# First pair's stacks spread by TensorE from their parts, value bias added by VectorE, and the start of a linear-attention kernel reordered

## The edit

For pair 0, `load_first` becomes three accumulating matmuls for each operand and half, which spread 16 rows of each part over the 128 rows of a stack by a constant 0/1 matrix; a copy on ScalarE (keys) or VectorE (queries) brings the stack from PSUM to SBUF. The second half of the queries of pair 0 goes through the scratch tensor as the other pairs do, and is written later, in `attend_a`. The value bias, before a matmul of one row of ones, is now added by VectorE on the way from PSUM, which takes the place of ScalarE's copy. The PSUM banks of the start are dealt out anew; the 9 later loads of `wo` are issued before the second half's keys are written; `begin` holds more turns (PE 4, DVE 4, POOL 4, ACT 2), in another order; and in `attend_a` the weight loads come behind the fifth and sixth replicated rows instead of the third and fourth.

```diff
@@ -243,16 +243,14 @@
     GROUPS = ((1, 2), (2, 4), (4, PAIRS))
-    DIRECT = 2 * PARTS
     def __init__(self, nc, ctx, scratch):
         self.scratch = scratch
         self.stack = ctx.enter_context(nc.sbuf_tensor("qk_st", [P, 2, PAIRS, SEQ], BF16))
         self.rq = ctx.enter_context(nc.sbuf_tensor("rq_rep", [P, 2, BLK], F32))
-        self.first_loaded, self.k1_first_loaded = (ctx.enter_context(nc.semaphore(n))
-                                                   for n in ("first_loaded", "k1_first_loaded"))
+        self.spread_ps, self.k_first, self.q_first = (ctx.enter_context(nc.semaphore(n))
+                                                      for n in ("spread_ps", "k_first", "q_first"))
         self.loaded = [ctx.enter_context(nc.semaphore(f"group_loaded{i}")) for i in range(len(self.GROUPS))]
         self.q1_loaded = ctx.enter_context(nc.semaphore("q1_loaded"))
         self.rq_loaded = [ctx.enter_context(nc.semaphore(f"rq_loaded{s}")) for s in range(2)]
@@ -264,18 +262,10 @@
         self.written = [[ctx.enter_context(nc.semaphore(f"{name}_written{g}")) for g in range(2)]
                         for name in ("q", "k")]
-    def load_first(self, sp, a, u, groups, loaded):
-        for p in groups:
-            first, terms = p * PARTS, min(PARTS, self.TERMS - p * PARTS)
-            for head in range(2):
-                elements = slice(head * HD, (head + 1) * HD)
-                rows = head * TERM_ROWS + first * HD
-                if a == 1:
-                    src = self.parts[elements, u, 1, 0:terms, :]
-                else:
-                    src = bc(self.parts[elements, u, 0, p, :], 1, [HD, terms, BLK])
-                sp.dma_start(self.stack[rows:rows + terms * HD, a, 0, u * BLK:(u + 1) * BLK], src).then_inc(loaded, 16)
+    def load_first(self, pe, nc, out, a, g, p):
+        nc.tensor.matmul(out, self.spread[:, a * PARTS + p, :], self.parts[0:self.PAIR_ROWS, g, a, p, :],
+                         start=p == 0, stop=p == PARTS - 1).then_inc(self.spread_ps, 1)
     def write_q(self, sp, g, rows):
@@ -364,15 +354,14 @@
         stacks = self.stacks
         if n == 0:
-            pe.wait_ge(stacks.first_loaded, 16 * 2 * stacks.DIRECT)
-            if j >= BT:
-                pe.wait_ge(stacks.k1_first_loaded, 16 * stacks.DIRECT)
+            pe.wait_ge(stacks.q_first, 1)
+            pe.wait_ge(stacks.k_first, j // BT + 1)
         for group, loaded in zip(stacks.GROUPS, stacks.loaded):
             if n == group[0]:
                 pe.wait_ge(loaded, 16 * 3)
         if n == PAIRS:
-            pe.wait_ge(stacks.q1_loaded, 16 * (1 + stacks.DIRECT))
+            pe.wait_ge(stacks.q1_loaded, 16 * 2)
         for a in range(2):
             rows = slice(a * TERM_ROWS, (a + 1) * TERM_ROWS)
             last = self.nc.tensor.matmul(out[a], self.k_st[rows, hp, j * P:(j + 1) * P],
@@ -405,7 +394,7 @@
         if j == 0:
             if n == 0:
-                pe.wait_ge(self.v_ready, 1)
+                pe.wait_ge(self.v_ready, BLOCKS)
             else:
                 pe.wait_ge(self.gq_ready, n)
@@ -557,11 +546,12 @@
-BEGIN_TURNS = {"act": 1, "dve": 2, "pool": 2, "pe": 1}
-def begin(nc, block, semaphore, x_dram, w_qkv, b_qk, b_v, ident_in, perm_in, cos_in, sin_in, cosT_in, sinT_in, x, ident,
-          eps, att):
+BEGIN_TURNS = {"act": 2, "dve": 4, "pool": 4, "pe": 4}
+def begin(nc, block, semaphore, x_dram, w_qkv, b_qk, b_v, ident_in, perm_in, pick_in, cos_in, sin_in, cosT_in, sinT_in,
+          x, ident, eps, att):
@@ -579,7 +569,8 @@
         w = sb("w", [P, 3 * D])
         perm = sb("perm", [P, P])
         bias_qk = sb("bias_qk", [P, 2])
-        bias_v = sb("bias_v", [1, D])
+        bias_v = sb("bias_v", [P, D])
+        stacks.spread = sb("spread", [stacks.PAIR_ROWS, 2 * PARTS, P], BF16)
         cos = sb("cos", [P, SEQ_TILES, HD])
         sin = sb("sin", [P, SEQ_TILES, HD])
@@ -594,14 +585,14 @@
         k_cos, k_sin = sb("k_cos", [P, BT, D]), sb("k_sin", [P, BT, D])
         q_cos, q_sin = sb("q_cos", [P, BLK]), sb("q_sin", [P, BLK])
         parts, rqT = stacks.parts, stacks.rqT
-        ones = sb("ones", [1, P])
         idle = sb("idle", [P, BLK], BF16)
         ps_x = att.ps_g
         ps_qk = {(0, K): att.ps_l[:, 0, :], (0, Q): att.ps_l[:, 1, :], (1, K): att.ps_g[:], (1, Q): att.ps_first[:, 2, :]}
-        ps_v = [bank.rearrange("p (t d) -> p t d", d=D) for bank in (att.ps_g[:], att.ps_first[:, 2, :])]
+        ps_v = [bank.rearrange("p (t d) -> p t d", d=D) for bank in (att.ps_first[:, 1, :], att.ps_g[:])]
         ps_k = att.ps_y[:].rearrange("p (t d) -> p t d", d=D)
-        ps_swapped = [att.ps_first[:, 1, :], att.ps_y[:]]
+        ps_swapped = [att.ps_g[:], att.ps_y[:]]
+        ps_rows = {(0, K): att.ps_l[:, 0, :], (0, Q): att.ps_l[:, 1, :], (1, K): att.ps_first[:, 2, :]}
         x_loaded = [sem(f"x_loaded{g}") for g in range(BLOCKS)]
         w_loaded, rest_loaded, set_up, idle_set = sem("w_loaded"), sem("rest_loaded"), sem("set_up"), sem("idle_set")
@@ -612,7 +603,7 @@
         v_ps, swapped_ps, k_ps = sem("v_ps"), sem("swapped_ps"), sem("k_ps")
         k_products, q_cos_ready = sem("k_products"), sem("q_cos_ready")
         v_ready, rk_ready, q_sin_ready = att.v_ready, att.rk_ready, att.q_sin_ready
-        W_LOADS, REST_LOADS = 3, 6
+        W_LOADS, REST_LOADS = 3, 7
         def add_rotated(eng, ops, g):
@@ -620,6 +611,11 @@
             ops.tensor_tensor(att.rk[:, :, g * BT:(g + 1) * BT, :].rearrange("p h t f -> p t h f"),
                               k_cos[:].rearrange("p t (h f) -> p t h f", f=2 * HD),
                               k_sin[:].rearrange("p t (h f) -> p t h f", f=2 * HD), ALU.add).then_inc(rk_ready, 1)
+        def copy_rows(eng, copy, a, g, spread, copied):
+            eng.wait_ge(stacks.spread_ps, spread)
+            copy(stacks.stack[:, a, 0, g * BLK:(g + 1) * BLK], ps_rows[g, a]).then_inc(copied, 1)
         @block.sync
         def _(sp):
@@ -633,52 +629,41 @@
                 sp.dma_start(dst, src).then_inc(w_loaded, 16)
             load_x(1)
             per_head = lambda table: bc(table, 0, [HEADS, HD, SEQ])
-            for dst, src in ((bias_v[:], b_v.unsqueeze(0)), (perm[:], perm_in), (cos[:], cos_in), (sin[:], sin_in),
+            for dst, src in ((stacks.spread[:], pick_in[0:stacks.PAIR_ROWS, ROUTED + 1:, :]),
+                             (bias_v[:], row_to_all(b_v)), (perm[:], perm_in), (cos[:], cos_in), (sin[:], sin_in),
                              (cosT[:], per_head(cosT_in)), (sinT[:], per_head(sinT_in))):
                 sp.dma_start(dst, src).then_inc(rest_loaded, 16)
             for dst, src in att.wo_loads[0:EARLY_LOADS]:
                 sp.dma_start(dst, src).then_inc(att.wo_loaded, 16)
-            for p in range(2):
-                sp.wait_ge((part0_ready, part1_ready)[p], 2)
-                stacks.load_first(sp, Q, 0, (p,), stacks.first_loaded)
             sp.wait_ge(part2_ready, 1)
-            stacks.load_first(sp, K, 0, range(PARTS), stacks.first_loaded)
+            stacks.write_k(sp, 0, stacks.REST)
             sp.wait_ge(part2_ready, 2)
-            stacks.load_first(sp, Q, 0, (2,), stacks.first_loaded)
-            stacks.write_k(sp, 0, stacks.REST)
             stacks.write_q(sp, 0, stacks.REST)
-            sp.wait_ge(part2_ready, 3)
-            stacks.load_first(sp, K, 1, range(PARTS), stacks.k1_first_loaded)
-            stacks.write_k(sp, 1, stacks.REST)
+            for dst, src in att.wo_loads[EARLY_LOADS:]:
+                sp.dma_start(dst, src).then_inc(att.wo_loaded, 16)
             stacks.wait_written(sp, K, 0)
             stacks.wait_written(sp, Q, 0)
-            for group, loaded in zip(stacks.GROUPS[0:2], stacks.loaded):
-                for a in WHICH:
-                    stacks.load(sp, a, group, 0, loaded)
-                if group == stacks.GROUPS[0]:
-                    stacks.wait_written(sp, K, 1)
-                stacks.load(sp, K, group, 1, loaded)
+            for a in WHICH:
+                stacks.load(sp, a, stacks.GROUPS[0], 0, stacks.loaded[0])
+            sp.wait_ge(part2_ready, 3)
+            stacks.write_k(sp, 1, stacks.REST)
+            stacks.wait_written(sp, K, 1)
+            stacks.load(sp, K, stacks.GROUPS[0], 1, stacks.loaded[0])
             sp.wait_ge(rqT_ready, 1)
             for n in range(2):
                 stacks.load_rq(sp, n)
-            for dst, src in att.wo_loads[EARLY_LOADS:]:
-                sp.dma_start(dst, src).then_inc(att.wo_loaded, 16)
-            for a, u in ((K, 0), (Q, 0), (K, 1)):
-                stacks.load(sp, a, stacks.GROUPS[2], u, stacks.loaded[2])
-            sp.wait_ge(part2_ready, 4)
-            stacks.load_first(sp, Q, 1, range(PARTS), stacks.q1_loaded)
-            stacks.write_q(sp, 1, stacks.REST)
+            for group, loaded in zip(stacks.GROUPS[1:], stacks.loaded[1:]):
+                for a, u in ((K, 0), (Q, 0), (K, 1)):
+                    stacks.load(sp, a, group, u, loaded)
         @block.vector
```

(164 more changed lines are left out.)

## What the kernel has to compute

```python
def _L0_attn_a_ref(x, w_qkv, b_qkv, w_out, b_out):      # x: 4 x 1024 x 128, H = 16 heads of hd = 8
    qkv = x @ w_qkv + b_qkv
    q, k, v = jnp.split(qkv, 3, axis=-1)
    q, k, v = (to_heads(q), to_heads(k), to_heads(v))
    q = jax.nn.elu(q) + 1
    k = jax.nn.elu(k) + 1
    rot_q = apply_rope(q)
    rot_k = apply_rope(k)
    attn_num = jnp.einsum('bhid,bhjd->bhij', rot_q, rot_k)
    attn_denom = jnp.einsum('bhid,bhjd->bhij', q, k)
    attn_weights = attn_num / attn_denom
    out = jnp.einsum('bhij,bhjd->bhid', attn_weights, v)
    out = out.transpose(0, 2, 1, 3).reshape(B, N, D)
    return out @ w_out + b_out

x = x + _L0_attn_a_ref(_layernorm(x, axis=-1), ...)
x = x + _L0_ffn_ref(_layernorm(x, axis=-1), ...)
x = x + _L0_attn_b_ref(_layernorm(x, axis=-1), ...)
x = x + _L0_ffn_ref(_layernorm(x, axis=-1), ...)
```

## Baseline

| | |
|---|---|
| measured runs | 317.93, 337.66, 336.15 us |
| profiled execution, its own time | 319.18 us |
| its span, slowest core (core 1) | 317.4 us |
| spans of the eight cores | 314.6 to 317.4 us |
| mean granted clock of the cores | 0.961 to 0.967 |
| busy: PE, DVE, ACT, POOL | 91%, 72%, 75%, 39% |

### Its profile

One profiled execution on the slowest core, in us unless ns is written; L12 is line 12 of the kernel. 1 busy time (PEld: TensorE's weight loads), 2 busy tenths in 40 slices (PEclk: granted clock), 3 DMA queues, 4 the chain that ended last, 5 costly groups with the idle time before them and its releaser, 6 DMA issues. The chain is left out here.

```text
span 317.4 us, 4558 instructions; the slowest of 8 cores (314.6 to 317.4 us)
## 1 busy us (share of the span) xinstructions
PE 288.6 (91%) x1467; PEld 124.2 (39%) x1467; DVE 229.9 (72%) x538; ACT 238.1 (75%) x313; POOL 123.4 (39%) x119
## 2 busy tenths in 40 slices
PE   7769599997999999999799999999999998889995
PEld 2335122231222222242232333324445997544465
DVE  4883678765768867789877888994679587855743
ACT  2853599997999999999999999995878004511950
POOL 0070487665566767444434444443335002000000
PEclk9975599997999999999999999999999999999999
DMA  5618665779222112202202202300000000000001
GB/s 123 163 33 243 172 181 136 218 192 241 72 35 34 13 22 34 30 5 33 30 6 33 33 2 34 36 0 0 0 2 0 0 3 0 0 2 1 1 2 33
DMA packets 17178, 17.46 MB, mean 55 GB/s; under 512 B 2401, under 2 KB 13922, under 8 KB 17154
## 3 DMA queue, kind: packets, MB, share of 16 engines
q1 hardware_dynamic: 17154, 17.17, 25.1%
HBM read 8.51 MB, written 3.93 MB: 39 GB/s over the span
## 5 line engine op out<-in xcount | busy, mean ns | idle before, releaser
L556 POOL TENSOR_TENSOR r_m<-r_m,r_l 128x512 f32<-128x512 f32 x64 | 81.9, 1280 | 86.7 <-ACT r_l L488 86.7
L488 ACT ACTIVATE r_l<-r_l 128x1536 f32<-128x1536 f32 (+2 forms) x65 | 96.8, 1491 | 0.0
L413 PE MATMUL ps_g<-r_m,kv 128*64 128x512 f32 x256 | 70.3, 626 | 9.1 <-DVE gq L522 8.6
L473 ACT ACTIVATE r_l<-ps_l 128x1024 f32<-128x1024 f32 x64 | 66.9, 1045 | 7.3 <-PE ps_l L378 7.3
L413 PE MATMUL ps_g<-r_l,kv 128*64 128x512 f32 x256 | 67.1, 599 | 0.0
L512 DVE TENSOR_TENSOR r_m<-r_l,ps_first 128x512 f32<-128x512 f32 x64 | 43.9, 686 | 31.4 <-ACT r_l L488 31.0
L498 DVE COPY r_m<-ps_second 128x512 f32<-128x512 f32 x64 | 43.8, 685 | 10.0 <-PE ps_second L378 9.9
L506 DVE TENSOR_TENSOR r_l<-r_m,ps_first 128x512 f32<-128x512 f32 x64 | 43.9, 686 | 2.0
L479 ACT ACTIVATE r_l<-r_l 128x512 f32<-128x512 f32 x64 | 41.9, 654 | 2.0 <-DVE r_l L506 2.0
L413 PEld LDWEIGHTS ps_g<-r_l,kv 128*64 128x64 f32 x256 | 19.1, 139 | 37.1 <-issue 27.7
L1405 PE MATMUL b_ps_u<-f_xnT,up 128*128 128x512 f32 x60 | 29.6, 608 | 0.1
(11 more groups left out here) (188 smaller groups left out, 311.7 us busy)
## 6 DMA issues: line engine op xcount, KB each, us to landing
rq_rep<-rqT SPq DMA_DIRECT2D x16, 256.0 KB, 4.3
qk_st<-qk_scr SPq DMA_DIRECT2D x3, 512.0 KB, 7.1
qk_scr<-parts SPq DMA_DIRECT2D x2, 672.0 KB, 4.2
qk_scr<-parts SPq DMA_DIRECT2D x4, 336.0 KB, 5.0
qk_scr<-parts SPq DMA_DIRECT2D x4, 224.0 KB, 5.5
qk_st<-qk_scr SPq DMA_DIRECT2D x1, 896.0 KB
qk_st<-qk_scr SPq DMA_DIRECT2D x3, 256.0 KB, 4.5
up<-in_up_t_dram SPq DMA_DIRECT2D x1, 640.0 KB, 9.5
```

Source lines behind the costliest of these rows:

```text
L413: last = self.nc.tensor.matmul(self.ps_g[a * KV:(a + 1) * KV, :], self.kv[:, hp, a, j, :], r[:, a, :], start=j == 0, stop=j == SEQ_TILES - 1)
L473: self.nc.scalar.activation(self.r_l[:, (k + 1) % L_SLOTS, L_HEADS], self.ps_l[:], ACT.Ln).then_inc(self.l_logs, 1)
L488: self.nc.scalar.activation(r, r, ACT.Exp, scale=-1.0).then_inc(self.inverted, 1)
L556: self.nc.gpsimd.tensor_tensor(r, r, self.product[:, k % L_SLOTS, :], ALU.mult).then_inc(self.first_inverted, 1)
```

## Measured

Run time went down by 1.0%.

| | before | after |
|---|---|---|
| median of the runs compared | 319.1 us | 316.0 us |
| ratio, 95% interval | | 0.9897 [0.987, 0.9924] |
| profiled execution, its own time | 319.18 us | 314.29 us |
| its span, slowest core | 317.4 us (core 1) | 312.5 us (core 5) |
| its spans, eight cores | 314.6 to 317.4 | 309.3 to 312.5 |

The change gains 1.0%, about 3.3 us by the ratio (the medians lie 3.1 apart). Of nine runs of each kernel, the two of each above 330 us, in a state in which one die runs slower than the other, are left out of the comparison. The profiled execution of the new kernel was the fastest of its nine, so its trace shows nearly 2 us more gain than the typical run.

What follows compares the result with a forecast made beforehand. The prediction took ScalarE's 2.8 us rhythm as the bound: 2 to 2.5 us from an earlier fifth logarithm, plus half of a 2.1 us later stall, about 3.5 us in sum. From 317.9 us it expected 314.3, range 309 to 318.5.

Steps and rivals of the forecast that it cites:

- ScalarE's rhythm of 2.8 us: From 42.67 us, ScalarE's three activations of a turn repeat every 2.8 us for some 60 turns; an earlier start is the gain.
- first scores near 18.2 us: At the start, without waiting for the copies of the first stacks, the first scores begin 6 us earlier than 24.26 us.
- the write of the second half's keys near 29.5 us: At turn 4, via memory: write starts near 29.5 us instead of 32.2, its load lands near 39 against about 42.
- a use of 2.1 us and the swap, 1 to 2 us: Work PE must still do after that load lands, ahead of the scores for ScalarE's fifth logarithm.
- the fifth logarithm near 43 us: ScalarE's fifth 128x1024 logarithm starts near 43 us instead of 45.46, a gain of 2 to 2.5 us.
- a later wait of a rotation: Stall at 73.8 to 78.6 us for replicated rows, costing ScalarE 2.1 us; half of it may go.
- ends the fifth product near 38 us: In the start, VectorE with about 2.1 us added work ends the fifth product near 38 us, against 44.07 before.
- the way to a slower kernel: Reordered writes and weight loads queue ahead of a rotation's rows: new 5 us stall, ending at 325 us; slower by over 2%: 0.07.
- The total of 3.5 us: Whole kernel: the gain at the fifth logarithm and part of the later stall, summed to about 3.5 us.
- absolute 314.3 us: Whole kernel: expected time after the change, counted from 317.9 us, range 309 to 318.5.

## Afterwards

### Why the prediction was right, and which of its terms were off

**The main cause.** The gain is the spread by TensorE. It takes the small copies out of the path to the first scores: they start at 19.05 us instead of 24.26 in the slowest core, and the first logarithm at 19.8 instead of 25.75 on the mean of the eight cores. With the spread undone and the 18 small copies back, in the new order of turns, the kernel takes 323.7 us against 316.0, about 7.5 us more by the ratios to the kernel before (1.0132 and 0.9897). Of that, 1.6 us on the mean of the cores, and 3.3 to 3.5 in the three that ended last, is a later stall, as this trial issued the nine projection loads later, right ahead of the loads of pairs 2 and 3. Some 4 to 6 us are left to the spread. The rest of the change, which is the new order of turns and loads and the value bias on VectorE, is no gain by itself: without the spread it is 1.3% slower than the kernel before, of which the later stall is 0.5% by the mean and up to 1.1% by the cores that ended last. How much it costs, if anything, is therefore open, and so is what the spread would give in the old order, which was not run.

**Why a lead of 9 us is worth 3.3 us.** Each turn has one logarithm of 128x1024 on ScalarE, and its start, as a mean of the eight cores of the profiled executions, tells how far the new kernel is ahead: 9.0 us at the fourth, 5.6 at the fifth. The 3.4 us between them go to pair 1, whose keys of the second half pass through memory behind nine projection loads in SyncE's program. When that write was put ahead of the loads, and these behind pair 1's loads and the first replicated rows, the DMA wait of TensorE (1.7 to 3.9 us in six of eight cores) shrank to at most 0.2 us, and the time fell from 316.0 to 312.4 us, 0.978 of the kernel before instead of 0.990. With the write moved, the lead falls only from 8.2 us to 7.7 there. The wait is 2.0 us of the 3.4 on the mean of the cores; the slowest core shows a further price, as TensorE came out of its wait at the lower clock, and the use and the swap behind it took 5.3 us to the fifth logarithm, 3.7 in the slowest core of the kernel with the write moved. The forecast named this path as what would take the early start back, and it is shown.

**The rest, from 5.6 to 3.3 us.** About 0.9 us goes between turns 32 and 48 (46.5 us before, 47.4 after, mean of the cores): 0.3 us in one step of 3.12 us instead of 2.80, in all eight cores, whose cause was not looked into, and the other 0.6 as a mean over the cores where, in five of eight, TensorE's clock fell to its lower level for a few us. It gains 0.3 us at turn 14, where two cores of the kernel before waited for a rotation, and 0.3 behind turn 48. So the mean span of the profiled executions is 5.2 us shorter. The rest is in what is compared. The profiled execution was a fast one: over seven runs of each kernel the mean of the eight spans fell from 316.0 to 311.4 us, 4.6 us. The metric is the slowest core: over the same runs its span fell from 317.8 to 314.1 us, 3.7 us; spans of a run lay 2 to 5 us apart before and 3 to 6 us apart after. And these seven runs of the kernel before were taken in the session of the experiments; against those of the new kernel's own session the time fell by 3.3 us.

**Term by term.**

- Forecast: the kernel is bound by ScalarE's rhythm of 2.8 us, and what counts is when it starts. This held. The steps between logarithms are 2.80 us in both traces, and the distance from the ninth logarithm to the end is 258.9 and 259.1 us on the mean of the cores.
- Forecast: first scores near 18.2 us, 6 us earlier. They came at 19.05 in the slowest core, 5.2 us earlier, but this core's parts came at 17.41 instead of 16.40, which is more than the miss. The six spread matmuls took 1.47 us together at the full clock; 0.6 us each at the low one had been assumed.
- Forecast: the write of the second half's keys near 29.5 us, its load landing near 39 instead of about 42. The write started at 28.76, and the load had landed at 36.75. The step was right and 2 us too pessimistic at its end. In the kernel before, no core waited for the loads of pair 1, so their earlier landing alone gave nothing; the early start ran into them.
- Forecast: then a use of 2.1 us and the swap, 1 to 2 us, so 3 to 4 us from the landing to the fifth logarithm. It was 5.3 us (36.75 to 42.08), with the granted clock at 0.50 from 38 to 40 us and 0.69 from 40 to 42. This miss of over 1 us hides a part of the one above.
- Forecast: the fifth logarithm near 43 us, a gain of 2 to 2.5 us. It came at 42.08 in the slowest core, 3.4 us earlier, and 5.6 us earlier on the mean of the cores. This term was too small. One core's trace was taken for all: in the two cores whose start was late (first logarithm at 22.60 and 21.22), the DMA had landed in time, and the fifth came at 40.13 and 39.54.
- Forecast: a later wait of a rotation costs 2.1 us, and half of it may go. This was mis-sized. That stall was in the profiled slowest core (5.19 us between two logarithms instead of 2.80), 0.35 us in one other, and in none of the six others. It is gone in the new kernel, but without it the slowest core of that execution would have been another at 316.9 us instead of 317.4, so it was worth 0.5 us at most. The sum had counted about 1 us for it.
- Forecast: VectorE, with 2.1 us more, ends the fifth product near 38 us. The product ended at 39.07 in the slowest core of the trace, behind a DMA wait of 2.0 us; the added work did not set the end.
- Forecast as the way to a slower kernel: a rotation waits for rows queued behind the reordered writes and weight loads, a new stall of 5 us. It did not come. In the new kernel VectorE waits for replicated rows in no core, in the kernel before in two (1.5 and 1.1 us).

The total of 3.5 us came out near the measured 3.3 in part by luck: the lead at the fifth logarithm was forecast at 2 to 2.5 us and was 5.6 on the mean, and what takes it back to 3.3 at the end, the clock drop and the slowest of eight cores among them, was not in the forecast. Its absolute 314.3 us lies 1.7 below the measured 316.0, as it was counted from 317.9 us, the fastest run of the kernel before, whose median is 319.1.

The Trainium skill, "DMA: Bandwidth & Descriptors", section "Anatomy of one DMA", says that a semaphore wait of a DMA is done by the issuing sequencer ahead of dispatch. The trace agrees: SyncE's next issue stands at 34.48 us, behind its wait for the write that it had issued by 29.68. The same section puts the fixed cost of one DMA at about 2 us, most of it the receipt of the write, for DMAs issued by GpSimd; all of this kernel's are issued by SyncE, so no run here shows it.

### What to carry to other kernels

When a start is made faster, look for the next consumer that still goes through the old, slow path, and for whatever stands ahead of its producer in a queue that is worked in order; here nine loads that nobody needed for another 20 us stood there, and moving them behind cut about 1% of the kernel's time. An order that pays with one delivery can cost without it, so take the parts of a change apart before crediting one. And compare all cores, not only the profiled slowest one: a stall in one core, or a lead in most, says little about the slowest of eight.

### What the runs showed of the hardware that was not expected

- TensorE's granted clock fell in the new kernel where it had not before, at turn 42, where TensorE waits for the rotated sum of a round (`gq`), 1.36 us before and 1.63 after. In the kernel before it is idle for 1.69 to 1.70 of the 3 us ahead of the first matmul behind that wait, in every core, and all eight keep a clock of 1.00. In the new kernel it is idle for 1.95 to 1.96 us, in every core, and five fall while three keep it. The other kernels that were run repeat both: with the spread undone it was idle for 1.69 to 1.70 us and no core fell; with the key write moved, the query swap moved, or both, it was idle for 1.95 to 1.96 us and 13 of 24 cores fell. Core 7 of the new kernel, by stretches of 4 us (us, busy time and instructions of PE, PEld, DVE, ACT, POOL, then granted clock, DMA share, GB/s):

```profile
144.00:148.00 4.00, 2.04 (x12) 0.65 (x12) 3.59 (x9) 3.79 (x5) 2.42 (x2) 0.99 0.01 2
148.00:152.00 4.00, 4.00 (x14) 0.93 (x12) 2.68 (x7) 2.87 (x4) 1.40 (x2) 0.59 0.58 66
152.00:156.00 4.00, 4.00 (x22) 1.31 (x20) 3.56 (x7) 4.00 (x5) 1.28 (x1) 1.00 0.00 0
```

  And the 4 us behind the wait in core 6, then in core 7, of the same execution:

```profile
147.58:151.58 4.00, 4.00 (x20) 1.15 (x20) 3.92 (x10) 4.00 (x5) 1.72 (x2) 1.00 0.58 66
...
147.70:151.70 4.00, 4.00 (x12) 0.93 (x12) 2.84 (x6) 2.87 (x4) 1.70 (x2) 0.57 0.58 66
```

  0.57 and 0.59 are stretches mostly at the lower of the two levels, 1.2 GHz, and in core 7 two logarithms stand 4.13 us apart there, in cores 0, 1 and 6, which kept the clock, 2.90 to 2.91. Core 6 was idle as long as core 7 (1.95 of 3 us against 1.96). Why the same idle time costs the clock in one core and not in the next was not tried and stays open.

- The start of a core goes with that clock too. Core 0 of the new kernel's execution had a clock of 0.50 from 12 to 16 us and 0.68 from 16 to 20, its first logarithm came at 22.60 us, and core 4, at 1.00 in both stretches, had it at 18.47. Whether the clock or something ahead of it made the late start was not taken apart.

- A small DMA holds SyncE no shorter than a large one: in the kernel before, 12 copies of 16 or 24 KB took 8.58 us, 0.7 us each with the waits between them, and the nine projection loads of 32 KB take 6.37 us in the new one, also 0.7 us each, while the two writes of 672 and 224 KB take 0.43 and 0.45 us. In this kernel the issue, and not the bytes, is what a small DMA costs SyncE.
